# Expert weights split in pieces, biases copied ahead, and short passes at the end of each expert

### Which function is being tuned?

```python
probs = softmax(x @ router_w.T)                 # 4096 tokens, E = 8, D = 256
token_probs, idx = top_k(probs, 2)
for each expert e:                              # F = 1024
    y = gelu(x @ wg_w[e].T + wg_b[e])
    h = y * (x @ w1_w[e].T + w1_b[e])
    acc += (h @ w2_w[e].T + w2_b[e]) * gate[e]  # 0 where e wasn't chosen
x = layernorm(x + acc)
```

### Which lines change?

GpSimd splits the weights in pieces of 256 columns, 8 for each instruction of before, and no longer splits or loads any for an expert that doesn't come. VectorE copies the biases of the next expert at the start of an expert instead of its own. Routing pads each expert to a multiple of 128 rows (a unit, at least 3 for each expert) and not of 256. With n units, an expert runs (n - 1) // 2 blocks of 256 rows, and then one pass of 128 rows (n odd) or two (n even). Loading and transposing the input still take 256 rows in every pass; the products, Gelu, the hidden split and the store take 128 in a short one. Since passes have different lengths, routing also writes a table of the first row of each.

```diff
-NBLK = NTOK * 2 // BLK + E
+UNITS = NTOK * 2 // P + 3 * E
+NBLK = UNITS // 2 + E
...
+            link(V.tensor_scalar(whole[:, :], run[:, a, NT - 1], float(P - 1), None, ALU.add))
...
+            link(V.tensor_copy(needi[:, :], whole[:, :]))
+            link(V.tensor_single_scalar(needi[:, :], needi[:, :], P.bit_length() - 1, ALU.arith_shift_right))
+            link(V.tensor_copy(need[:, 0], needi[:, :]))
+            link(V.tensor_scalar(need[:, 0], need[:, 0], 3.0, None, ALU.max))
+
+            link(V.tensor_scalar(whole[:, :], need[:, 0], -1.0, None, ALU.add))
+            link(V.tensor_copy(needi[:, :], whole[:, :]))
+            link(V.tensor_single_scalar(needi[:, :], needi[:, :], 1, ALU.arith_shift_right))
+            link(V.tensor_copy(whole[:, :], needi[:, :]))
+            link(V.tensor_tensor(need[:, 1], need[:, 0], whole[:, :], ALU.subtract))
...
+            link(V.tensor_copy(starts[:, :], lates[:, :]))
...
+        PIECE = 256
+        PIECES = [slice(k, k + PIECE) for k in range(0, CT * F, PIECE)]
...
+        def blocks(eng, e, body):
+
+            lo, hi = span(eng, e)
+            mid = eng.value_load(bounds[0:1, bass.ds(e + 2 * E, 1)], min_val=1, max_val=NBLK - 1)
+            with eng.Fori(lo, mid) as blk:
+                body(blk, BLK)
+            with eng.Fori(mid, hi) as blk:
+                body(blk, P)
...
+            def move(blk, rows):
+                sp.wait_ge(x_turned, blk + 2)
+                load_x(first_row(blk + 2))
+                own_row = first_row(blk, UNITS - 2)
+                sp.wait_ge(y_ready, blk + 1 + 1)
+                sp.dma_start(g["ys"][bass.ds(own_row, rows)].rearrange("(i p) n -> p i n", p=P), yout[:, 0:rows // P, :]
+                             ).then_inc(y_out, 16)
...
-                            last = nc.tensor.matmul(gu[:, f % 4, n, :], wh[:, par, n, wp, at:at + P], xh[:, xp, ct, :],
+                            last = nc.tensor.matmul(gu[:, f % 4, n, 0:rows], wh[:, par, n, wp, at:at + P],
+                                                    xh[:, xp, ct, 0:rows],
...
-                for i in range(2):
+                for i in range(rows // P):
...
+            def split_next(e, use, par):
+
+                lo, _ = span(pool, e)
+                pool.wait_ge(down, lo * FT + 8)
+                pool.wait_ge(w_in[1 - par], use * 48)
+                pool.sem_inc(passed_w, 1)
+                for n in range(3):
+                    for at in PIECES:
+                        last = nc.gpsimd.tensor_copy(wh[:, 1 - par, n, 0, at], raw[:, 1 - par, n, at])
+                last.then_inc(w_high, 1)
+                pool.wait_ge(w_high, e + 2)
+                for n in range(3):
+                    for at in PIECES:
+                        last = nc.gpsimd.tensor_tensor(wh[:, 1 - par, n, 1, at], raw[:, 1 - par, n, at],
+                                                       wh[:, 1 - par, n, 0, at], ALU.subtract)
+                last.then_inc(w_low, 1)
...
+            with pool.Fori(0, E // 2 - 1) as pair:
                 for par in range(2):
...
+                    split_next(pair * 2 + par, pair + (1 + par), par)
+            split_next(E - 2, E // 2, 0)
...
+            def load_biases(e, par):
+
+                nc.vector.tensor_copy(bcur[:, par], ball[:, :, bass.ds(e, 1), :].rearrange("p k a f -> p k (a f)")
+                                      ).then_inc(biases, 1)
...
-                    lo, hi = span(dve, e)
-                    nc.vector.tensor_copy(bcur[:, par], ball[:, :, bass.ds(e, 1), :].rearrange("p k a f -> p k (a f)")
-                                          ).then_inc(biases, 1)
                     dve.wait_ge(biases, e + 1)
                     dve.sem_inc(passed, 1)
-                    with dve.Fori(lo, hi) as blk:
+                    load_biases((e + 1) % E, 1 - par)
```

More of the change, by code:

```diff
@@ L87, in constants @@
     order = np.tile(np.arange(E, 0, -1, dtype=np.float32), (P, NT))
-    return {"c_rot": rot, "c_pk": pk, "c_mask": mask, "c_ident": ident, "c_before": before, "c_order": order}
+    count = np.tile(np.repeat(np.arange(NBLK + 2, dtype=np.float32), E), (P, 1))
+    return {"c_rot": rot, "c_pk": pk, "c_mask": mask, "c_ident": ident, "c_before": before, "c_order": order,
+            "c_count": count}
 def load_sinusoids(eng, d, keys, sem):
@@ L1022, in load_weights, with stage_route @@
                   d["w2"][bass.ds(e, 1)].rearrange("a (t p) n -> p (a t) n", p=P)).then_inc(w["in"][par], 16)
-def stage_route(nc, d, g, w, x1, logits, gates, slots, bounds):
+def stage_route(nc, d, g, w, x1, logits, gates, slots, bounds, starts):
     with ExitStack() as ctx:
@@ L1051, in stage_route @@
         slotf = sb("slotf", [P, NT], F32)
-        need = sb("need", [P, E], F32)
+        need = sb("need", [P, 2, E], F32)
+        whole = sb("whole", [P, E], F32)
+        tails = sb("tails", [P, E], F32)
         needi = sb("needi", [P, E], I32)
-        upto = sb("upto", [P, 2, E], F32)
+        first = sb("first", [P, 2, E], F32)
+        upto = sb("upto", [P, 2, 2, E], F32)
+        count = sb("count", [P, NBLK + 2, E], F32)
+        late = sb("late", [P, NBLK + 2, E], F32)
+        lates = sb("lates", [P, NBLK + 2], F32)
         r_ps = ctx.enter_context(nc.psum_tensor("r_ps", [P, 2, NT * E], F32))
@@ L1070, in _ @@
             sp.dma_start(before[:, :], d["c_before"]).then_inc(const_in, 16)
+            sp.dma_start(count[:, :, :].rearrange("p t e -> p (t e)"), d["c_count"]).then_inc(const_in, 16)
         @block.scalar
@@ L1116, in _ @@
             link(V.tensor_tensor(probs[:, :, :], expd[:, :, :], wide(row[:, :]), ALU.mult))
-            dve.wait_ge(const_in, 32)
+            dve.wait_ge(const_in, 48)
             for k in range(2):
@@ L1142, in _ @@
             aside(V.tensor_tensor(rank[:, :, :], rank[:, :, :], total[:, :, :], ALU.subtract))
-            link(V.tensor_scalar(need[:, :], run[:, a, NT - 1], float(BLK - 1), None, ALU.add))
+            link(V.tensor_scalar(whole[:, :], run[:, a, NT - 1], float(P - 1), None, ALU.add))
             aside(V.tensor_tensor(rank[:, :, :], rank[:, :, :], run[:, a], ALU.add))
-            link(V.tensor_copy(needi[:, :], need[:, :]))
-            link(V.tensor_single_scalar(needi[:, :], needi[:, :], BLK.bit_length() - 1, ALU.arith_shift_right))
@@ L1147, in _ @@
-            link(V.tensor_copy(need[:, :], needi[:, :]))
-            link(V.tensor_scalar(need[:, :], need[:, :], 1.0, None, ALU.max))
-            link(V.tensor_copy(upto[:, 0], need[:, :]))
+            link(V.tensor_copy(needi[:, :], whole[:, :]))
+            link(V.tensor_single_scalar(needi[:, :], needi[:, :], P.bit_length() - 1, ALU.arith_shift_right))
+            link(V.tensor_copy(need[:, 0], needi[:, :]))
+            link(V.tensor_scalar(need[:, 0], need[:, 0], 3.0, None, ALU.max))
@@ L1150, in _ @@
+            link(V.tensor_scalar(whole[:, :], need[:, 0], -1.0, None, ALU.add))
[3 more added lines that the diff above has]
+            link(V.tensor_tensor(need[:, 1], need[:, 0], whole[:, :], ALU.subtract))
+            link(V.tensor_copy(upto[:, 0], need[:, :, :]))
             u, step = 0, 1
             while step < E:
-                aside(V.tensor_copy(upto[:, 1 - u, 0:step], upto[:, u, 0:step]))
@@ L1153, in _ @@
-                link(V.tensor_tensor(upto[:, 1 - u, step:], upto[:, u, step:], upto[:, u, 0:E - step], ALU.add))
+                aside(V.tensor_copy(upto[:, 1 - u, :, 0:step], upto[:, u, :, 0:step]))
+                link(V.tensor_tensor(upto[:, 1 - u, :, step:], upto[:, u, :, step:], upto[:, u, :, 0:E - step], ALU.add))
                 u, step = 1 - u, 2 * step
-            link(V.tensor_tensor(need[:, :], upto[:, u], need[:, :], ALU.subtract))
-            aside(V.tensor_copy(bounds[:, 0:E], need[:, :]))
@@ L1157, in _ @@
-            aside(V.tensor_copy(bounds[:, E:2 * E], upto[:, u]))
-            link(V.scalar_tensor_tensor(out=rank[:, :, :], in0=need[:, :].unsqueeze(1).to_broadcast(full),
-                                        scalar=float(BLK), in1=rank[:, :, :], op0=ALU.mult, op1=ALU.add))
+            link(V.tensor_tensor(first[:, :, :], upto[:, u], need[:, :, :], ALU.subtract))
+            link(V.scalar_tensor_tensor(out=rank[:, :, :], in0=first[:, 0].unsqueeze(1).to_broadcast(full),
+                                        scalar=float(P), in1=rank[:, :, :], op0=ALU.mult, op1=ALU.add))
@@ L1165, in _ @@
                 dve.wait_ge(placed, k + 1)
+            link(V.tensor_tensor(whole[:, :], first[:, 1], whole[:, :], ALU.add))
+            aside(V.tensor_copy(bounds[:, 0:E], first[:, 1]))
+            aside(V.tensor_copy(bounds[:, E:2 * E], upto[:, u, 1]))
+            aside(V.tensor_copy(bounds[:, 2 * E:3 * E], whole[:, :]))
+            table = [P, NBLK + 2, E]
+            aside(V.tensor_tensor(tails[:, :], upto[:, u, 1], whole[:, :], ALU.subtract))
+            link(V.tensor_tensor(late[:, :, :], count[:, :, :], whole[:, :].unsqueeze(1).to_broadcast(table), ALU.subtract))
```

(96 more changed lines are left out.)

### What did one profiled run look like?

How to read it: one execution, slowest core, us unless ns; L and a number is a source line. 1 busy time by engine, 2 the same in 40 slices (tenths; PEclk the granted TensorE clock), 3 DMA queues, 4 the chain that set the end, 5 groups by cost and what they waited for, 6 DMA issues and landing times. The chain is left out here.

```text
span 2925.4 us, 58048 instructions
## 1 busy us (share of the span) xinstructions
PE 2472.7 (85%) x18000; PEld 1297.9 (44%) x18001; DVE 2088.7 (71%) x4374; ACT 1476.7 (50%) x1931; POOL 970.1 (33%) x988
## 2 busy tenths in 40 slices
PE   5739999999999999999999999981098888898860
PEld 2303433433334333343433434261077777787750
DVE  4549998998998989989989999353045555545546
ACT  3303666666666666666666666721043433434320
POOL 5513423424333242332423424333702222202226
PEclk9857999999999999999999999995599999999985
DMA  9995111111111111120110110023311221202214
GB/s 216 215 152 201 24 38 35 34 33 32 33 37 35 26 46 23 26 54 15 34 46 15 41 39 1 1 65 128 102 66 68 72 72 65 72 29 72 72 51 143
DMA packets 170448, 184.80 MB, mean 63 GB/s; under 512 B 26344, under 2 KB 152424, under 8 KB 170088
## 3 DMA queue, kind: packets, MB, share of 16 engines
q1 hardware_dynamic: 140408, 116.08, 16.7%
q10 hardware_dynamic: 20064, 35.92, 4.0%
q0 software_dynamic: 9744, 29.89, 3.0%
HBM read 120.87 MB, written 60.56 MB: 62 GB/s over the span
## 5 line engine op out<-in xcount | busy, mean ns | idle before, releaser
L762 DVE TENSOR_REDUCE part<-mx_ps 128x1 f32<-128x512 f32 (+1 forms) x2048 | 1240.3, 650 | 131.9 <-PE mx_ps L535 105.0
L706 ACT ACTIVATE prob<-sc_ps 128x1024 f32<-128x1024 f32 x1024 | 992.0, 1021 | 464.7 <-PE sc_ps L560 275.7
L535 PE MATMUL mx_ps<-kmax,qop 96*128 96x512 f16 (+3 forms) x2400 | 710.7, 349 | 52.5 <-DMA qop<-scratch_qs 48.4
L572 PE MATMUL acc<-prob,vals 128*32 128x512 f32 x4096 | 545.5, 605 | 6.0 <-POOL prob L832 6.0
L535 PEld LDWEIGHTS mx_ps<-kmax,qop 96*128 96x128 f16 x2400 | 210.1, 98 | 595.6 <-DVE part L762 330.8
L1281 PE MATMUL gu<-xh,half 128*128 128x256 f16 x3552 | 437.6, 278 | 12.6 <-issue 11.0
L804 POOL TENSOR_SCALAR_AFFINE_SELECT prob<-prob 128x256 f32<-128x256 f32 x256 | 104.5, 408 | 1008.0 <-ACT prob L706 1008.0
L1281 PEld LDWEIGHTS gu<-xh,half 128*128 128x128 f16 x3552 | 351.1, 100 | 66.4 <-issue 20.6
L560 PE MATMUL sc_ps<-qop,kexp 97*128 97x512 f16 (+3 forms) x1280 | 360.3, 347 | 3.9 <-ACT joint L706 0.8
L1387 DVE SCALAR_TENSOR_TENSOR hid<-gu,bcur,act_out 128x256 f32<-128x256 f32 x296 | 142.5, 483 | 297.6 <-ACT act_out L1333 297.6
L1333 ACT ACTIVATE act_out<-gu,bcur 128x256 f32<-128x256 f32 x296 | 140.0, 474 | 400.8 <-PE gu L1281 400.7
(11 more groups left out here) (136 smaller groups left out, 1957.4 us busy)
## 6 DMA issues: line engine op xcount, KB each, us to landing
qop<-scratch_qs SPq DMA_DIRECT2D x480, 64.0 KB, 2.3
raw<-in_w ACTq DMA_DIRECT2D x20, 1024.0 KB, 9.8
scratch_xs<-zero POOLq DMA_DIRECT2D x21, 512.0 KB, 12.4
raw<-in_wg ACTq DMA_DIRECT2D x10, 1024.0 KB, 5.1
xin<-scratch_xs SPq DMA_DIRECT2D x39, 256.0 KB, 2.7
scratch_ys<-yout SPq DMA_DIRECT2D x37, 256.0 KB, 2.2
scratch_qs<-stg SPq DMA_DIRECT2D x16, 512.0 KB, 7.1
scratch_vs<-vst SPq DMA_DIRECT2D x32, 256.0 KB, 8.2
```

What stands on the lines that cost most here:

```text
L535: last = nc.tensor.matmul(bank[:, col:col + width], q(cls), kmax[0:NSPLIT, h, run[0] * P:run[0] * P + width], start=True, stop=True, skip_ ...
L572: last = nc.tensor.matmul(acc[32 * h:32 * h + 32, :], vals[:, key_block(c, step), h, :], prob[:, (2 * step + h // 2) % NP, h % 2, :], star ...
L706: nc.scalar.activation(into, sc_ps[:, pair, :, :], ACT.Exp, scale=SCALE).then_inc(exped, 1)
L762: nc.vector.reduce_max(into, mx_ps[:, pos % NM, 0:width], AX).then_inc(slot_free, 1)
```

### How long did it take before?

| | |
|---|---|
| Time, median of 3 runs | 2918.26 us (2914.14 to 2919.91) |
| Span of the profiled execution | 2925.4 us |
| TensorE matmul busy | 2472.7 us (85%) |
| VectorE busy | 2088.7 us (71%) |
| ScalarE busy | 1476.7 us (50%) |
| GpSimd busy | 970.1 us (33%) |

### What was expected?

TensorE was taken to set the pace in the expert stage, waiting for hh in first blocks while GpSimd splits weights. The terms -40 - 5 + 10 + 2 = -33 us gave 2885 us, range 2855 to 2910.

### Faster or slower?

Faster: a run takes 2.3% less time than it did.

The changed kernel takes 2850.47 us (2848.21 to 2852.09, 4 runs) against 2919.09 us for the kernel before beside it: a ratio of 0.9768 with a 95% interval of 0.9755 to 0.9780, or 68.6 us less. Forecast were 2885 us.

A forecast was written before the change was run, and what follows sets the result against it.

The forecast's parts named there:

- the pieces: First block of each expert: GpSimd split pieces an eighth as long shorten TensorE's waits for hh; credited 40 us.
- the short passes: Expert stage: 128-row passes at about 12 us each, with five odd and three even counts guessed, gain 5 us.
- the second loops: Expert stage: the second loop of each expert costs perhaps 1.3 us, 10 us in all.
- routing: Routing, changed to pad experts to 128-row units: adds 2 us.
- The step that VectorE gets in after one piece: GpSimd's weight split: with pieces an eighth as long, VectorE gets in after about half a microsecond, which the schedule absorbs.
- Copying the biases early: Expert stage: copying biases early removes a wait of the same kind as hh's behind GpSimd; no separate size given.
- The case against: Short passes cost 15 us or more, each second loop 4 us, half the GpSimd blocking stays: about 2935 us; slower 0.05.

### Why the direction was right and the size wrong

The forecast was 33 us less, by 40 from the pieces, 5 from the short passes, less 10 for the second loops and 2 for routing. Measured were 68.6 less. The main cause is two gains of like size: GpSimd's weight subtractions no longer hold VectorE, and through it TensorE, in the first block of an expert (together, first blocks cost 63.1 us over quiet ones before and 19.0 after), and 29 full blocks and 10 short passes do what 37 full blocks did (632.7 to 603.0 us). With the pieces alone put back to whole instructions, the kernel was 0.9889 of the one before in place of 0.9768, 35 us slower; with full blocks alone put back, 0.9890, 36 us slower. The two don't simply add up, as told below.

1. Pieces, said to bring 40 us: the first blocks gave 44.1, so the term was right in size. The mechanism was that a VectorE subtraction with both inputs in SBUF (`hh`, which makes the low f16 half of the hidden rows for the down product) waits for the whole GpSimd subtraction: 3.89 us for one of 0.41 where GpSimd's took 4.16. That was so: with the subtractions alone made whole again, the kernel was 0.9922 of the one before. 5.7 us of the 44.1 come from the last expert, which no longer has a split (its first block took 24.30 us and takes 18.57). That the size came out is in part luck: the next step failed, and with full blocks all of the change but the short passes brought 32 us (0.9890); the longer ends of experts (step 5) made up for it.

   The Trainium skill, in "SBUF — State Buffer", section "SBUF: two separate sides", says that VectorE and GpSimd share a port pair: of a GpSimd instruction that reads SBUF and a VectorE instruction with two SBUF inputs, whichever starts first has the pair for the whole instruction, and the other is blocked. The holds of 3.89 us agree.

2. The step that VectorE gets in after one piece, half a microsecond, failed for the casts. Every `hh` subtraction that met the casts in pieces of 0.35 us, 18 of them in four traces, was held until 0.27 to 0.28 us behind the last cast: up to 2.52 us in the changed kernel and up to 3.75 with full blocks. Casts in pieces also last 8.3 us, whole ones 5.6. With full blocks, making the casts whole again won 24 us (0.9890 to 0.9808); with short passes, where TensorE begins an expert later behind the casts, there was no difference that the interval shows (0.9768 and 0.9744). Splitting the casts brought nothing.

   By the same section of the Trainium skill, the lock lasts one instruction; for a row of casts that is too little, as the hold of 3.70 us, ten casts long, shows.

3. Short passes, said to bring 5 us, brought 29.7: this is the term that was most mis-sized, and it failed in two steps. Five odd and three even counts were guessed; six odd and two even they were. And a pass was put at 12 us, the middle of 9 to 15, and took 10.71, since matmuls of 128 columns started 0.056 us apart, at the lower bound of 0.057 to 0.114. With 12 us, six and two give 16.8 us (6 x 5.1 - 2 x 6.9); with 10.71 they give 29.7 (6 x 6.39 - 2 x 4.32). The upper bound, 175.1 us busy for 1536 matmuls of the attention stage, was a misreading. These stand in groups of three, and busy time counts the end of the third, which runs beside the next group. TensorE's timeline of the kernel before:

```profile
1002.74 0.33 PE L540 MATMUL mx_ps<-kmax,qop 96*128 96x128 f16 x3
1002.91 0.38 PE L535 MATMUL mx_ps<-kmax,qop 96*128 96x512 f16 x1
```

   By the starts three of them take 0.17 us, 0.057 each: there too the price was half that of 256 columns.

4. The second run-time loop of each expert, put at 1.3 us an expert (from no row) and 10 us in all: entering the short pass costs nothing (17.10 us from the start of the last full block to the start of the short pass, like any block). What was paid is at the change of expert, where TensorE stood for 2.6 to 3.0 us in place of 1.4 to 1.8; by the distances between starts that is 4.3 us in all.

5. The longer ends of experts both give and take, which no step of the forecast had. They let the casts get ahead, so that fewer `hh` are held: first blocks cost 19.0 us with short passes and 31.2 with full ones, casts in pieces in both. But they are followed by a lower TensorE clock, as the windows of the changed kernel show (us; busy times of PE, PEld, DVE, ACT, POOL; granted clock; DMA share, GB/s):

```profile
2191.00:2195.00 4.00, 4.00 (x36) 3.38 (x36) 1.20 (x3) 1.25 (x3) 4.00 (x13) 1.00 1.04 411
...
2258.00:2264.00 6.00, 5.47 (x36) 4.10 (x37) 1.64 (x3) 3.02 (x6) 5.92 (x18) 0.76 1.04 400
```

   In the second expert the first 36 matmuls ran at the full 2.4 GHz and took 4.10 us. In the third, after a stand of 2.98 us, the mean granted clock was 0.76, part of the stretch at the 1.2 GHz level, and they took 5.47. From the third to the eighth expert these matmuls took 5.47 to 6.75 us, 10.4 us above 4.10 each. That all of this is lost isn't shown: in the second expert, at the full clock, `hh` waited for the casts instead, and the first block cost 2.53 us over a quiet one, where those of the third to seventh cost 2.13 to 2.95. Only in the last expert, without a split, is the lower clock the whole cost, 1.5 us.

   Waits for `hh` were followed by a lower clock too. With full blocks and casts in pieces it was 0.51 for 6 us behind a wait of 3.47 us in the second expert. There the 36 matmuls behind the wait took 6.82 us in place of 3.94. Before the change, the mean over the first block was 0.86 to 0.87 in the third to eighth experts and 1.00 in the second; yet the fourth's first block took 24.31 us and the second's 24.27, for there the waits set the time. So here the lower clock cost time only where no wait covered it, and its share of the gain is not known.

6. Copying the biases early, said to remove a wait of the same kind: with each expert's biases copied at its own start again, the kernel was 0.9753 of the one before, against 0.9768. It brings nothing that shows here.

7. Routing, put at 2 us: from its first matmul to the first gate/up product 114.23 us before and 115.11 after.

8. The case against, passes of 15 us, 4 us for each second loop and half of the blocking left, was put at about 2935 us. Its own terms come to about 2960 (28 + 32 - 20 + 2 = 42 us more).

The terms add up: -29.7 - 44.1 + 4.3 + 0.9 = -68.6 us. Other inputs would have other odd and even counts.

### What carries over to other kernels?

Where a fast engine shares something with a slow one, look for an instruction that now and then takes far longer than in quiet stretches, and cut the long instruction that it waits for; but cut each kind alone and look, for here a row of short casts held VectorE to its end, and lasted longer than whole ones. Price a matmul by the distance between starts in a dense stream: the busy time of short groups, divided by their number, gave twice the price here. Read counts that set the sum (here odd or even) from the data before the sum is made. A pause that one change adds can hide a conflict of another, so both have to be measured together and apart.

### What had not been expected of the hardware

- With full blocks and casts in pieces, ten back-to-back GpSimd casts of 0.35 us held a VectorE subtraction for 3.70 us and let it go 0.27 us behind the last (2192.53 to 2192.80), while GpSimd subtractions of 0.63 us let it in after some 0.5 us or less in most experts. In two kernels with whole casts, the first expert's `hh` was held for 6.25 and 6.35 us by subtractions in pieces. What decides between the two is open.
- Gate/up products of 128 columns, each with a weight load of its own, started 0.056 us apart, against 0.109 for 256 columns in a quiet stretch (18 matmuls in 1.97 us). Half the width took half the time, though one weight load lasts 0.099 us on average: the loads stayed hidden.
